# Moving a ScalarE copy behind the second gate, pairing two mask multiplies and moving a projection to another PSUM bank

### What does this kernel compute?

```python
xn = layernorm(x)
# mixer: 4 heads of 64 channels, 16 states each
z, xBC, dt_raw = split(rmsnorm(xn, norm1_w) @ in_proj_w.T)
u, Bm, Cm = split(silu(causal_conv4(xBC)))          # Bm, Cm normalised
dt = softplus(dt_raw + dt_bias); A = exp(A_log)
def step(w, ys):                                     # along the 512 tokens
    S  = 1 / (1 + dt_t**2 * A)
    w  = S * (w - dt_t * A * ys + dt_t * B_t * u_t)
    ys = ys + dt_t * w
    o  = einsum('bhdn,bn->bhd', ys, C_t)
h = xn + ((o + D * u) * silu(z)) @ out_proj_w.T
hn = rmsnorm(h, norm2_w)
s = h + (silu(hn @ gate_w.T) * (hn @ up_w.T)) @ down_w.T    # 352 inner features
# quantised branch: rows of xn rounded to int8, int8 weights
g = silu((round(xn / x_scale) @ weight_q.T) * x_scale * weight_scale + bias)
out = x + s * g
```

### What does the change do?

ScalarE's copy of the own query blocks stands behind the second gate's silu and the second scaling of the quantised branch, where it stood ahead of the table load and the first gate. The step's projection writes columns 512 to 1023 of W0, and VectorE reads it there. TensorE's first output matmuls of a pair's first sequence no longer wait for dt, the second ones do, and they stand ahead of the third state term. VectorE does both mask multiplies of the first sequence in a row, then the end of dt, and rounds the quantised rows between the second and the third step of the state.

```diff
             def project_step(nxt, b):
-                return mm(W0[HL * b:HL * b + HL, 0:SEQ], wrep[:], xrT[:, nxt, b, TAPS - 1:], start=True, stop=True)
+                return mm(W0[HL * b:HL * b + HL, SEQ:], wrep[:], xrT[:, nxt, b, TAPS - 1:], start=True, stop=True)
...
                     state_terms(k, 0, 0)
                     state_terms(k, 0, 1)
+                    if not has_n:
+                        pe.wait_ge(s_ready, 2 * k)
+                    outputs_within(k, 0, 0)
                     if has_n:
                         pe.wait_ge(dt_ready, n + 1)
-                    else:
-                        pe.wait_ge(s_ready, 2 * k)
-                    outputs_within(k, 0, 0)
+                    outputs_within(k, 0, 1)
                     state_terms(k, 0, 2)
                     outputs_from_state(k, 0, 0)
-                    outputs_within(k, 0, 1)
                     outputs_from_state(k, 0, 1)
                     scores(k, 1)
...
                     last_tap(n, 1, nxt)
-                    place_own_queries(n)
                 act.preload_act_table_set("silu_and_others")
...
                 if cur:
                     gate(1)
                     scale_quantised(k, par, 1)
+                if cur and has_n:
+                    place_own_queries(n)
...
-                    V.tensor_scalar(dt[:], W0[:, 0:SEQ], c(C_DTB), 40.0, ALU.add, ALU.min).then_inc(sp_min, 1)
+                    V.tensor_scalar(dt[:], W0[:, SEQ:], c(C_DTB), 40.0, ALU.add, ALU.min).then_inc(sp_min, 1)
                 if cur:
                     mask_scores(k, 0, 0)
-                if has_n:
-                    round_quantised(n)
+                    mask_scores(k, 0, 1)
+                if has_n:
                     if not cur:
+                        round_quantised(n)
                         token_stats(k + 2)
 
                     dve.wait_ge(sp_ln, n + 1)
-                    V.scalar_tensor_tensor(dt[:], W0[:, 0:SEQ], c(C_DTB), dt[:], ALU.add, ALU.max).then_inc(dt_ready, 1)
+                    V.scalar_tensor_tensor(dt[:], W0[:, SEQ:], c(C_DTB), dt[:], ALU.add, ALU.max).then_inc(dt_ready, 1)
                     dve.wait_ge(ss_mm, n + 1)
                     V.tensor_scalar(bcs[:], Y[:, 0:BCW], 1e-19, None, ALU.max).then_inc(ss_guard, 1)
                 if cur:
-                    mask_scores(k, 0, 1)
-                    advance_state(k, 0, range(CB - 1))
+                    advance_state(k, 0, range(2))
+                    if has_n:
+                        round_quantised(n)
+                    advance_state(k, 0, (2,))
```

### Where does the old version spend its time?

How to read it: one execution, slowest core, us unless ns; L and a number is a source line. 1 busy time by engine, 2 the same in 40 slices (tenths; PEclk the granted TensorE clock), 3 DMA queues, 4 the chain that set the end, 5 groups by cost and what they waited for, 6 DMA issues and landing times. The chain is left out here.

```text
span 589.5 us, 12031 instructions
## 1 busy us (share of the span) xinstructions
PE 449.1 (76%) x4784; PEld 291.8 (49%) x4784; DVE 434.3 (74%) x706; ACT 322.1 (55%) x585; POOL 194.6 (33%) x192
## 2 busy tenths in 40 slices
PE   0540888697869879697986978597886988688785
PEld 0210575265724566264743656255743657246654
DVE  6893789597886888678895878878894878824632
ACT  2763656556556566556546466565665475462251
POOL 5214310474024610355114730336103620243006
PEclk9965889897998979898898979989897979979989
DMA  6014001202031201212031110312011010301001
GB/s 185 1 36 112 3 2 41 74 18 56 2 78 37 73 2 29 56 31 73 3 67 45 43 33 1 76 37 72 2 43 36 19 54 3 78 1 54 22 0 36
DMA packets 34117, 24.05 MB, mean 41 GB/s; under 512 B 4624, under 2 KB 29456, under 8 KB 34064
## 3 DMA queue, kind: packets, MB, share of 16 engines
q1 hardware_dynamic: 34064, 23.28, 15.3%
HBM read 10.07 MB, written 4.19 MB: 24 GB/s over the span
## 5 line engine op out<-in xcount | busy, mean ns | idle before, releaser
L494 PE MATMUL W<-hnT,wgu 128*128 128x512 f32 (+1 forms) x192 | 104.5, 680 | 43.8 <-ACT sg L873 34.4
L494 PEld LDWEIGHTS W<-hnT,wgu 128*128 128x128 f32 (+1 forms) x192 | 35.3, 201 | 92.7 <-ACT sg L873 42.3
L359 POOL TENSOR_TENSOR ke<-kc,fac 128x1024 f32<-128x1024 f32 x8 | 15.4, 1928 | 190.0 <-DMA fac<-fx 190.0
L1051 DVE TENSOR_TENSOR ff<-sg,W 128x1024 f32<-128x1024 f32 (+1 forms) x23 | 28.0, 1217 | 56.2 <-ACT sg L873 53.8
L391 PE MATMUL W<-xrT,win 128*128 128x512 f32 x128 | 61.6, 605 | 2.7 <-DVE u L964 2.7
L459 PE MATMUL W<-gs,uT 128*64 128x128 f32 x512 | 42.7, 319 | 26.3 <-DVE dt L1075 14.5
L964 DVE SCALAR_TENSOR_TENSOR u<-W,col,u 128x1018 f32<-128x1018 f32 (+2 forms) x48 | 60.7, 1278 | 1.1
L459 PEld LDWEIGHTS W<-gs,uT 128*64 128x64 f32 x512 | 33.9, 161 | 32.0 <-issue 18.9
L369 POOL TENSOR_TENSOR g<-g,row 128x1024 f32<-128x1024 f32 x8 | 18.8, 2349 | 85.4 <-ACT g L757 85.4
L517 PE MATMUL W<-wd,ff 128*128 128x128 f32 (+1 forms) x384 | 44.4, 275 | 0.1
L517 PEld LDWEIGHTS W<-wd,ff 128*128 128x128 f32 (+1 forms) x384 | 43.7, 191 | 1.4 <-DVE ff L1170 1.0
(11 more groups left out here) (151 smaller groups left out, 993.6 us busy)
## 6 DMA issues: line engine op xcount, KB each, us to landing
xa<-in_x SPq DMA_DIRECT2D x8, 512.0 KB, 3.7
kc<-kx SPq DMA_DIRECT2D x32, 128.0 KB, 2.4
qd<-qx SPq DMA_DIRECT2D x32, 128.0 KB, 2.4
xf<-in_x SPq DMA_DIRECT2D x8, 512.0 KB, 3.9
out<-res SPq DMA_DIRECT2D x16, 256.0 KB, 2.3
fac<-fx SPq DMA_DIRECT2D x32, 19.0 KB, 1.9
row<-in_rows SPq DMA_DIRECT2D x1, 384.0 KB, 4.5
wgu<-in_w_gu SPq DMA_DIRECT2D x1, 352.0 KB, 4.9
```

The costliest lines, as they stand in the source:

```text
L494: return mm(W[0:w, SEQ * b:SEQ * b + SEQ], wgu[:, which, P * f:P * f + w], hnT[:, SEQ * b:SEQ * b + SEQ], start=True, stop=True)
L1051: V.tensor_tensor(ff[0:w, f, :], sg[0:w, :], (W1, W0, W0)[f][0:w, :], ALU.mult).then_inc(ff_ready, 1)
```

### What were the times without the change?

| | before |
|---|---|
| time, median of 3 | 593.26 us |
| the profiled execution | 591.29 us, span 589.5 us |
| TensorE busy | 449.1 us (76%) |
| VectorE busy | 434.3 us (74%) |
| ScalarE busy | 322.1 us (55%) |
| GpSimd busy | 194.6 us (33%) |
| mean granted TensorE clock | 0.906 |

### What did the forecast say?

No single engine but a chain handing over between TensorE, VectorE and ScalarE was taken as the bound. 5.3 us (copy) and 2.4 us (masks, projection) a stage, times 7, gave 539 us; with next waits 543 us, range 532 to 558 us.

### What happened to the run time?

The edit saved 3.2% of the run time.

The kernel after takes 573.32 us (median of four runs, 573.08 to 575.61) against 593.07 us before (median of four runs, 590.98 to 593.83): a ratio of 0.968, 95% interval 0.965 to 0.972. Where the times of one kernel fall into two groups, ratios compare the faster group. It is 19.7 us faster, where 543 us, 50 us faster, had been forecast, and the time lies outside the range of 532 to 558 us.

What follows compares the result with a forecast made beforehand.

Steps and rivals of the forecast that it cites:

- The step that failed: Gates, once ScalarE's wait is gone: the convolution, ending at 311.39 us, bounds next; the third gate-up matmul runs without a pause.
- VectorE's own load: Steady stages: one of the next waits expected to take back a few us, between 539 us and the forecast 543 us.
- The removal of ScalarE's wait: Ahead of the first gate: the wait for the query transfer vanishes rather than moves; TensorE gains 4.9 us a stage.
- The copy's 1.1 us a stage coming back: ScalarE's copy in its new place, ahead of the token copy of u: takes back 1.1 us a stage.
- The masks and the projection's bank, 2.4 us a stage: Early in the stage: shorter waits for dt (2.0 us) and the state (1.1 us); 2.4 of 3.1 us counted.
- TensorE's pace after idling: Gate matmuls: after idling, four 512-column passes take 3.52 us instead of 1.98 us; 1.5 us a stage to be regained.
- The sum: Steady stages: 7.7 us a stage times 7 gives 54 us, from 593 to 539 us.
- The way to the other side that was named: Pause only moves to u's token copy and the down projection, matmuls staying slow: 1.5 us a stage more, about 604 us; slower 0.02.

### Why was the prediction wrong?

**The main cause.** The copy's move brought the first gate and all behind it forward, and with that VectorE's layer norm of a later pair came to run at the same time as GpSimd's multiplies. The layer norm's eight instructions grew from 2.14 us to 5.79 or 8.0 us a stage: 43.7 us of busy time in the six stages that have them, against 12.8 us before. (All of VectorE's busy time rose by 12.6 us only; the rms multiply behind the layer norm, which had met GpSimd before, fell from 19.9 to 9.6 us.) The product of the second gate stands behind them in VectorE's list, so TensorE, which had waited 34.1 us for the gate's silu, now waited 26.3 us for that product. Each multiply of GpSimd that the layer norm met held up one of its eight instructions until the multiply was over: in one stage three took 1.96, 2.43 and 2.49 us beside multiplies of 1.98, 2.34 and 2.34 us, the other five 0.33 to 0.34 us. With GpSimd held until the layer norm is done, and nothing else different, the changed kernel takes 534.6 us instead of 573.3 us. The clash costs 38.7 us, and 573.3 us is what is left of the gain beside it.

**The step that failed** is the one that said what bounds the gates once ScalarE's wait is gone: the convolution's end comes next, "so the third gate-up matmul can run without a pause", and for all that follows, "VectorE's own load" among it, a few us were set aside (4 us, from a sum of 539 us to the forecast of 543 us). For the third of the six gate-up matmuls it is true (it ran at once). The sixth, which needs the second gate's product, then met a VectorE that was late by the clash, and in place of the 4 us the clash cost 38.7 us. The layer norm's 2.14 us in the old trace held for its old moment only. The rows that could have told stood in that trace: the layer norm began 0.5 us after GpSimd's query multiply had ended, and that rms multiply, VectorE's next but one, took 3.30 to 3.37 us beside GpSimd's scale multiply, where it takes 1.22 us at its shortest.

**What shows that it is this and not the copy.** With the layer norm in an accumulating form of the same instruction, which reads one scalar less, at the same time beside GpSimd's query multiply, each of its instructions takes 339 to 345 ns and the kernel 534.7 us, with the copy still in its new place; in the ordinary form single ones take up to 2.50 us. The page "SBUF — State Buffer" of the Trainium skill, section "Who interferes with whom", has the rule: VectorE's two-port forms contend with GpSimd, as do its instructions with two SBUF inputs where GpSimd's reads SBUF, and whichever issues later is blocked for the whole of the other's instruction; its list of forms that can be two-port leaves out the tensor_scalar that writes an accumulator. The traces agree with both halves: up to 2.50 us for a 0.34 us instruction beside GpSimd's of 1.9 to 2.5 us, and 0.345 us at most in the accumulating form. The page puts it down to a pair of ports that the two share, which no run here shows by itself. The one stage without a layer norm gained 8.7 us with the change as it was, the stages with 5.79 us of it 3.3 to 3.5 us, those with 8 us nothing.

**Point by point.**
- The removal of ScalarE's wait: right. The wait for the query transfer and TensorE's wait for the gate's silu are gone. Free of the clash, with GpSimd held, the copy's move alone takes the kernel from 591.9 to 542.9 us, 7.0 us a stage in seven stages; the forecast had 5.3 us, and 6.4 us before it took off the copy. In one stage compared, the stretch from the transposes ahead of the gates to the down projection alone gave 6.4 us (24.26 to 17.87 us). Moved alone with the clash it took 585.5 us.
- The copy's 1.1 us a stage coming back: mis-sized. Leaving the copy out of the clash-free kernel saves 3.8 us, 0.5 us a stage, only just clear of noise.
- The masks and the projection's bank, 2.4 us a stage: mis-sized. Alone they brought 1.0 us a stage (591.4 to 584.3 us), on top of the copy without the clash 1.2 us (542.9 to 534.6 us). The two waits that it counted did go: for dt from 12.2 to 4.9 us, for the state from 6.6 us to none that the profile lists, 13.9 us together, or 2.3 us in each of six stages. What was put at nothing is the growth of the wait for the masks, mostly those of the second sequence, from 7.8 to 15.2 us, 1.2 us a stage: with the masks and the projection changed alone, in one stage and counted from its first scores, VectorE came to those masks 3.0 us earlier but TensorE 4.1 us earlier. That longer wait, 2.28 us against 1.16 us, left the matmuls behind it at 1.98 us instead of 1.09 us.
- TensorE's pace after idling, 3.52 us instead of 1.98 us for four passes: right as a mechanism, and it came back at the new wait. In the kernel after, the passes behind the late product took 3.52 us where those ahead of it took 1.96 us. The granted clock was 1.00 (2.4 GHz) from 305.6 to 312.0 us, with TensorE busy 5.49 of 6.40 us, and 0.72 (part of the time at 1.2 GHz) from 312 to 318 us, a stretch that begins within 2.83 us of idling.
- The sum: free of the clash the change is worth 57 to 58 us (592 to 534.6 us), the forecast's sum was 54 us. That the sum is nearly right is partly luck: the copy's part was put too low (5.3 us a stage against 7.0 us) and the masks' part too high (2.4 us against 1.2 us). What was missing is a term of the other sign.
- The way to the other side that was named, that the removed pause only moves and TensorE stays at the slow pace through the token copy and the down projection, came about in part: a pause did come back, but at the late product, and in one stage the eight matmuls of the token copy behind it (L412) took 1.81 us instead of 1.04 us. The 48 of the down projection took 5.52 us as before, and the kernel was faster, not slower.

How the 38.7 us divide between VectorE's own delay (30.9 us more busy time in the layer norm, of which not all is on the path) and TensorE's slower pace behind it was not separated.

### What carries over to other kernels?

When a change brings a stretch forward in time, list what VectorE and GpSimd will do at the same moment then, not what they do at the same moment now: a duration read from the old trace holds only as long as the neighbour stays away. Where the two do meet, put the product that another engine waits for ahead of the operation that is blocked (539.3 us here, where that also moved most of the operation out of the clash), or hold GpSimd's work, which had slack, until VectorE is through (534.6 us); the hold alone gave nothing on the kernel before (592.4 us against 591.9 us). A stage that lacks one operation, here the seventh without a layer norm, is a free experiment that is already in the trace.

### What did the runs show of the hardware?

- GpSimd's multiply was hardly touched in the clash at the layer norm (1.98 us beside it, 1.93 us alone), while VectorE's work of 2.14 us took 5.79 or 8.0 us, with single instructions of 0.34 us taking up to 2.50 us.
- The accumulating form cost little where it was tried: eight subtractions with their accumulator reads took 2.23 us from first to last, the eight ordinary instructions 2.14 us without the clash. It leaves out the multiply by the reciprocal deviation, so it is no replacement as it stands.
